# Attention by single heads, scores in batches over six banks, division off ScalarE

### Which function is being tuned?

```python
# x: [8, 4096, 1024], 16 heads of 64
xn = layernorm(x)
q, k, v = xn @ q_w, xn @ k_w, xn @ v_w            # split into heads
q = q * sigmoid(unity_scale)
scores = q k^T / 8, kept where (j % 4 == 0) or |i - j| <= 8
attn = (softmax(scores) @ v) @ o_w + o_b
x_prev = xn shifted by one row
xr = mu_r*xn + (1-mu_r)*x_prev;  xk = mu_k*xn + (1-mu_k)*x_prev
ffn = sigmoid(xr @ W_r.T) * (square(relu(xk @ W_k.T)) @ W_v.T)
out = x + attn + ffn
```

### Which lines change?

A step is now a pair of key groups of one head instead of one group of both heads: four steps of the even head, four of the odd, and the band, still nine a pair. So that the two matmuls of a step can again stand on the two halves of the array, the keys and queries are held a second time with the halves swapped (`ktw`, `qw`), by DMA. Score slots go round three pairs of banks (0 to 5), and the scores of two consecutive steps are issued together. Each head is weighed into bank 6, with the sums as 65th row; fills have bank 7 alone. The sums go to DRAM, are gathered for four pairs at a time, inverted on VectorE and read back spread over the rows; only the last pair divides on ScalarE. Fills are dealt out by the table `BESIDE`, and two output blocks of tile 6 are put behind the last pair. The order of VectorE and of the DMA issues follows.

```diff
-KINDS = ("g0", "band", "g1", "g2", "g3", "g4", "g5", "g6", "g7")
+KINDS = (("even", 0), ("band", 0), ("even", 2), ("even", 4), ("even", 6),
+         ("odd", 0), ("odd", 2), ("odd", 4), ("odd", 6))
+NBATCH = NSTEP // 2
+WEIGHED = (((-1, 5), (-1, 6), (-1, 7)), ((-1, "bo"), (-1, 8)), ((0, 0), (0, 2)), ((0, 3), (0, "be"), (0, 4)),
+           ((0, 5), (0, 6)), ((0, 7), (0, "bo"), (0, 8)), ((1, 0),), ((1, 2), (1, 3)), ((1, "be"), (1, 4)))
+BESIDE = (2, 5, 1, 3, 5, 3, 5, 4, 4)
...
+    def pair_fills(p):
+        t, pr = divmod(p, 8)
+        if t == 0:
+            return [q_fill(1, 2 * pr), q_fill(1, 2 * pr + 1)] if pr < 4 else []
+        if t == NT - 1:
+            return [o_fill(t - 1, j) for j in ((), (), (), (), (0, 1), (2, 3), (4, 5), ())[pr]]
+        first = q_fill(t + 1, 2 * pr) if pr < 4 else o_fill(t - 1, 2 * pr - 8)
+        return [first, first + 1]
+    def fill_bank(n):
+        return 6 + n % 2 if n < 8 else (n % 6 if n >= NFILL - 10 else 7)
...
+        def swap_queries(p):            # sync engine
...
+            for to, of in ((slice(0, 64), slice(64, 128)), (slice(64, 128), slice(0, 64))):
+                sp.dma_start(out=qw[p % 4][to, :], in_=qT[t % 2][of, pr * 512:(pr + 1) * 512]
+                             ).then_inc(qw_ld[p % 4], 16)
+        def store_sums(p):
+            sp.wait_ge(den_evac, 2 * p + 2)
+            sp.dma_start(out=den_scr[p], in_=den[p % 2][0:128:64, :]).then_inc(den_st[p % 2], 16)
+        def gather_sums(b):
...
+            sp.dma_start(out=sums[b % 2][0:32 * m, :],
+                         in_=den_scr[4 * b:4 * b + m].rearrange("a h (c j) -> (a h c) j", c=16)
+                         ).then_inc(sums_ld, 16)
+        def spread_inverse(b):
+            sp.wait_ge(inverted, b + 1)
...
+            for h in range(2):
+                sp.dma_start(out=recb[64 * h:64 * h + 64, :].rearrange("p (a q) -> p a q", a=4)[:, 0:m, :],
+                             in_=rec_scr[b, 0:m][:, h, :].partition_broadcast(64)).then_inc(recb_ld, 16)
...
-            v.tensor_copy(ava, bank(4)).then_inc(av_evac, 1)
-            v.tensor_copy(avb, bank(5)).then_inc(av_evac, 1)
+        def take_head(p, h):
...
+            v.tensor_copy(ua[p % 6][half, :], bank(6)[0:64, :]).then_inc(av_evac, 1)
+            if p == LAST:
+                return
...
+            v.tensor_copy(den[p % 2][64 * h:64 * h + 1, :], bank(6)[64:65, :]).then_inc(den_evac, 1)
+        def invert(b):
+            v.reciprocal(inverse[b % 2][rows, :], sums[b % 2][rows, :]).then_inc(inverted, 1)
+        def scale_heads(p):
...
+            v.tensor_mul(attnT[t % 2][:, c], ua[p % 6], factor).then_inc(attn_done, 1)
...
-            b = 2 * (n % 2)
+            b = 2 * (n % 3)             # scalar engine
...
-            if k == 2 and p >= 1:
-                divide(p - 1)
...
+                if kind == "even":      # scores
+                    pe.matmul(bank(b), keys[lower, 0:128], q[lower, :], start=True, stop=True)
+                    inst = pe.matmul(bank(b + 1), keys_w[upper, :], qw[p % 4][upper, :], start=True, stop=True)
+        def weigh(p, k):
+            if g == 0 and p + h >= 1:
+                pe.wait_ge(av_evac, 2 * p + h)
+                pe.wait_ge(den_evac, min(2 * p + h, 2 * LAST))
+            pe.wait_ge(e_done, 9 * p + k + 1)
+            for i in range(2):
+                inst = pe.matmul(bank(6)[0:65, :], vs[:, w:w + 65], moving, start=(g + i == 0), stop=(g + i == 7))
...
+        for j in range(NBATCH + 2):
+            period, b = divmod(j, 9)
+            if 1 <= j < NBATCH:
+                pe.wait_ge(e_done, 2 * j - 1)
+                scores(2 * j)
+                scores(2 * j + 1)
+            for which, k in WEIGHED[b]:
+                p = 2 * period + which
...
+                    weigh(p, k)
+            if j < NBATCH:
+                if b == 0:
+                    beside = chain.from_iterable(fill(n) for n in pair_fills(2 * period) + pair_fills(2 * period + 1))
+                for _ in range(BESIDE[b]):
+                    next(beside, None)
+        for n in range(NFILL - 10, NFILL):
+            for _ in fill(n):
+                pass
```

More of the change, by code:

```diff
@@ L6 @@
 from contextlib import ExitStack
+from itertools import chain
 F32 = mybir.dt.float32
@@ L84, in build_nc @@
     sig = [B[:, 10240 + i * 1024: 10240 + (i + 1) * 1024].bitcast(F32) for i in range(2)]
[L85 to L88, removed]
+    xnT = B[:, 12416:16512]
+    xk = B[:, 16512:20608]
+    xr = B[:, 20608:24704]
+    kact = B[:, 24704:28800]
     diff = kact
-    ktcst = B[:, 28672:31744]
-    vst = [B[:, 31744 + i * 1536: 31744 + (i + 1) * 1536] for i in range(3)]
-    xn = [B[:, 36352 + i * 1024: 36352 + (i + 1) * 1024] for i in range(2)]
@@ L93, in build_nc @@
[L93 to L94 removed]
+    ktcst = B[:, 28800:31872]
+    vst = [B[:, 31872 + i * 1040: 31872 + (i + 1) * 1040] for i in range(3)]
+    xn = [B[:, 34992 + i * 1024: 34992 + (i + 1) * 1024] for i in range(2)]
+    krel = [B[:, 37040 + i * 512: 37040 + (i + 1) * 512] for i in range(2)]
+    xf3 = [B[:, 38064 + i * 1040: 38064 + (i + 1) * 1040] for i in range(2)]
     wq, wo = wk, wv
[L97 removed]
@@ L105, in build_nc @@
+    ua += [wfr[:, 4096 + i * 1024: 4096 + (i + 1) * 1024].bitcast(F32) for i in range(2)]
+    qw = [wfr[:, 6144 + i * 512: 6144 + (i + 1) * 512] for i in range(4)]
     attnT = [wfv[:, 0:4096], wfv[:, 4096:8192]]
-    bandv = [B[:, 0:6144], B[:, 6144:12288]]
+    bandv = [B[:, 0:4160], B[:, 4160:8320]]
+    recb = B[:, 8320:12416].bitcast(F32)
     xnq = xnT
-    yio = [B[:, 20480 + i * 2048: 20480 + (i + 1) * 2048].bitcast(F32) for i in range(4)]
+    yio = [xr[:, i * 2048:(i + 1) * 2048].bitcast(F32) for i in range(2)]
@@ L109, in build_nc @@
+    last_yio = yio + [xnq[:, i * 2048:(i + 1) * 2048].bitcast(F32) for i in range(2)]
     masks = ktcst
-    bandk = [B[:, 31744:31744 + 3328], B[:, 36352:36352 + 3328]]
+    bandk = [B[:, 31872:31872 + 3328], B[:, 35200:35200 + 3328]]
+    bpm = [B[:, 38528 + i * 1024: 38528 + (i + 1) * 1024] for i in range(2)]
+    sums = [B[:, 40576 + i * 128: 40640 + i * 128].bitcast(F32) for i in range(2)]
+    inverse = [B[:, 40640 + i * 128: 40704 + i * 128].bitcast(F32) for i in range(2)]
+    lnd = B[:, 31872:32896].bitcast(F32)
@@ L112, in build_nc, with place @@
+    rec = B[:, 32896:33920].bitcast(F32)
+    den = [obrep[:, i * 512:(i + 1) * 512] for i in range(2)]
+    def place(p, k):
+        return (8 * p + (k - 1 if k else 0)) % 5
     ps = es.enter_context(nc.psum_tensor("ps", [128, 4096], F32))
@@ L138, in build_nc @@
     wq_ld, wo_ld, mask_ld, edge_set = sem("wq_ld"), sem("wo_ld"), sem("mask_ld"), sem("edge_set")
+    kw_ld = sem("kw_ld")
+    qw_ld = [sem(f"qw_ld{i}") for i in range(4)]
     xq_ld = sem("xq_ld")
@@ L183, in build_nc, with o_block, y_buffer, y_loaded @@
     NFILL = 16 * NT
[L185 to L193, removed]
-        if t == 0:
-            return first + pr, None
-        return (None, None) if pr == 0 else (first, first + 1) if pr == 1 else (first + pr, None)
+    def pair_fills(p):
+        t, pr = divmod(p, 8)
+        if t == 0:
+            return [q_fill(1, 2 * pr), q_fill(1, 2 * pr + 1)] if pr < 4 else []
[5 more added lines that the diff above has]
+        return 6 + n % 2 if n < 8 else (n % 6 if n >= NFILL - 10 else 7)
+    def o_block(t, j):
+        f, half = divmod(j, 2)
+        return (f + 2) % 4 if t == NT - 1 else f, half
+    LAST = NPAIR - 1
+    def y_buffer(t, f):
+        return last_yio[f] if t == NT - 1 else yio[f % 2]
+    def y_loaded(t, f):
+        if t == NT - 1 and f >= 2:
+            return y2_ld[f], 16
+        return y2_ld[f % 2], 16 * (2 * t + f // 2 + 1)
+    def y_stored(t, f):
+        if t == NT - 1 and f >= 2:
+            return o_st[f], 16
+        return o_st[f % 2], 16 * (2 * t + f // 2 + 1)
     def x_buffer(n):
@@ L279, in sync_program, with load_rows @@
             sp.wait_ge(y_st[i], 16 * 2 * NT)
-        for t in range(NT):
-            if t + 1 < NT:
+        def load_rows(t, f):
+            if t == NT - 1 and f >= 2:
+                sp.wait_ge(fill_ps, q_fill(NT - 1, 7) + 1)
+            elif 2 * t + f // 2 >= 1:
+                sp.wait_ge(o_st[f % 2], 16 * (2 * t + f // 2))
+            r = 4 * t + f
+            sp.dma_start(out=y_buffer(t, f), in_=y_scr[r * 128:(r + 1) * 128, :]).then_inc(y_loaded(t, f)[0], 16)
+        def store_sums(p):
+            sp.wait_ge(den_evac, 2 * p + 2)
+            sp.dma_start(out=den_scr[p], in_=den[p % 2][0:128:64, :]).then_inc(den_st[p % 2], 16)
@@ L282, in sync_program @@
+        for p in range(NPAIR):
+            t, pr = divmod(p, 8)
+            if p + 2 < NPAIR:
+                swap_queries(p + 2)
+            if 1 <= p <= LAST:
+                store_sums(p - 1)
+                if p % 4 == 0:
+                    gather_sums(p // 4 - 1)
+                elif p % 4 == 1 and p >= 5:
+                    spread_inverse(p // 4 - 1)
+            if pr == 2 and t + 1 < NT:
                 if t >= 1:
```

(210 more changed lines are left out.)

128 lines of the change are left out of this document (69 added, 59 removed).

### What did one profiled run look like?

One profiled execution on the slowest core, in us unless ns is written; L12 is line 12 of the kernel. 1 busy time (PEld: TensorE's weight loads), 2 busy tenths in 40 slices (PEclk: granted clock), 3 DMA queues, 4 the chain that ended last, 5 costly groups with the idle time before them and its releaser, 6 DMA issues.

```text
span 1399.6 us, 20687 instructions; the slowest of 8 cores (1393.5 to 1399.6 us)
## 1 busy us (share of the span) xinstructions
PE 1302.8 (93%) x6912; PEld 523.5 (37%) x6912; DVE 641.5 (46%) x965; ACT 878.5 (63%) x1168; POOL 127.7 (9%) x112
## 2 busy tenths in 40 slices
PE   2569999999999999996999999999999999999995
PEld 1234444444444444442333333333333333333332
DVE  6522838383838383442334444333344444333432
ACT  1222424242424242421999999999999999999991
POOL 3101111111212021121000000000000000000000
PEclk9889999999999999998999999999999999999998
DMA  8993424242525152653505014140141421402111
GB/s 193 187 172 105 163 87 181 84 184 78 189 73 195 59 209 78 145 184 113 106 1 153 31 56 128 61 152 31 46 138 46 126 73 46 137 31 91 61 46 75
DMA packets 58396, 151.09 MB, mean 108 GB/s; under 512 B 4420, under 2 KB 22852, under 8 KB 56248
## 3 DMA queue, kind: packets, MB, share of 16 engines
q1 hardware_dynamic: 40760, 101.53, 22.8%
q0 software_dynamic: 17536, 48.24, 13.2%
HBM read 106.76 MB, written 57.67 MB: 117 GB/s over the span
## 4 chain that ended last, share of the span: by engine, by line
PE 81%; ACT 7%; DMA 6%; issue 2%; another core or an unknown queue 1%; DVE 1%; POOL 1%; SPq 0%; ACTq 0%; DVEq 0%; POOLq 0%
PE ps L618 37%; PE ps L731 16%; PE ps L723 10%; PE ps L692 7%; PE ps L679 7%; ACT W L598 6%; DMA W<-v_w 3%; PE ps L745 1%; DMA B<-x 1%; PE ps L716 1%; PE ps L609 1%; DMA y_scr<-B 1%; ACT W L595 1%; DMA B<-xnT_scr 0%
## 5 line engine op out<-in xcount | busy, mean ns | idle before, releaser
L598 ACT ACTIVATE W<-ps 128x1024 bf16<-128x1024 f32 x512 | 501.8, 1025 | 15.4 <-PE ps L723 7.4
L618 PE MATMUL ps<-W,B 128*128 128x512 bf16 x1536 | 339.9, 383 | 29.4 <-DMA W<-v_w 14.1
L731 PE MATMUL ps<-W,vs 128*128 128x512 bf16 x1024 | 309.9, 384 | 1.5 <-ACT W L598 1.5
L618 PE MATMUL ps<-B,W 128*128 128x512 bf16 x1024 | 228.0, 381 | 5.4 <-DMA W<-k_w 5.4
L618 PEld LDWEIGHTS ps<-W,B 128*128 128x128 bf16 x1536 | 150.6, 98 | 213.3 <-issue 38.4
L484 DVE COPY W<-ps 128x512 f32<-128x512 f32 x64 | 44.3, 692 | 381.9 <-PE ps L731 381.9
L679 PE MATMUL ps<-B,W 128*128 128x512 bf16 x512 | 151.7, 389 | 9.6 <-DVE B L472 6.3
L692 PE MATMUL ps<-W 128*128 128x512 bf16 x512 | 151.2, 386 | 5.3 <-DVE W L492 5.3
L618 PEld LDWEIGHTS ps<-B,W 128*128 128x128 bf16 x1024 | 100.0, 98 | 124.6 <-issue 8.6
L574 ACT ACTIVATE B<-ps 128x512 f32<-128x512 f32 x64 | 38.2, 597 | 155.1 <-PE ps L618 143.6
L731 PEld LDWEIGHTS ps<-W,vs 128*128 128x128 bf16 x1024 | 63.6, 98 | 114.5 <-issue 93.5
(11 more groups left out here) (65 smaller groups left out, 998.6 us busy)
## 6 DMA issues: line engine op xcount, KB each, us to landing
B<-x SPq DMA_DIRECT2D x64, 512.0 KB, 6.2
y_scr<-B POOLq DMA_DIRECT2D x32, 512.0 KB, 3.4
B<-y_scr SPq DMA_DIRECT2D x32, 512.0 KB, 13.4
out<-B POOLq DMA_DIRECT2D x32, 512.0 KB, 2.9
B<-v_scr SPq DMA_DIRECT2D x30, 324.0 KB
v_scr<-B SPq DMA_DIRECT2D x24, 384.0 KB, 2.3
xnT_scr<-B SPq DMA_DIRECT2D x8, 1024.0 KB, 11.1
B<-xnT_scr SPq DMA_DIRECT2D x8, 1024.0 KB, 4.8
```

What stands on the lines that cost most here:

```text
L598: a.activation(pbuf[g % 4], src, AF.Exp).then_inc(e_done, 1)
L618: inst = pe.matmul(bank(group_bank(n)), weights(i), moving(i), start=(i == 0), stop=(i == 7))
L731: inst = pe.matmul(bank(4 + h), vs[:, g * 1536 + pr * 192 + 64 * h: g * 1536 + pr * 192 + 64 * h + 128], pbuf[g % 4][:, h * 512:(h + 1) * ...
```

### How fast was the old version?

| | |
|---|---|
| median of 3 runs | 1399.85 us (1399.39 to 1400.25) |
| the profiled execution: time, span of its slowest core | 1401.15 us, 1399.6 us |
| spans of the 8 cores | 1393.5 to 1399.6 us |
| busy: TensorE, VectorE, ScalarE, GpSimd | 93%, 46%, 63%, 9% |
| busy in 860 to 960 us: TensorE, VectorE, ScalarE | 100.00, 40.60, 95.60 us of 100 |
| granted clock in 860 to 960 us, in 640 to 660 us | 1.00, 0.83 |
| DMA: moved, mean | 151.09 MB, 108 GB/s |

### What did the forecast say?

ScalarE and TensorE were both tight at about 11 us a pair; TensorE would become the limit. 55 × 10.4 + 9 × 9.25 = 655 us against 706, plus 3 us at the end: 54 us less, 1346 us, range 1324 to 1370.

### Did it help?

Change in run time: +4.9%.

| | before | after |
|---|---|---|
| runs | 1399.39 to 1400.25 us | 1465.5, 1469.7 and 1471.3 us |
| ratio | 1 | 1.0493, 95% interval 1.0466 to 1.052 |
| span of the profiled slowest core | 1399.6 us | 1468.1 us |
| first score matmul starts | 655.4 us | 649.8 us |
| last pair weighed | 1367.6 us | 1419.6 us |

The account below looks back on a forecast made before the run.

Parts of the forecast that it names:

- What bounded the kernel before: Pairs at 11.03 us: ScalarE works nearly all of it (11.1 us) and TensorE is as tight, 0.1 us per 64/128-row change.
- the batches: TensorE's changes between 64-row and 128-row matmuls: batches halve from nine to 4.5 a pair, 1.9 us becoming 0.95.
- The rate that was started from: Kernel before, 700 to 1340 us: 58 pairs of heads in 640 us, 11.03 us each.
- the pairs without projections: Tiles 0 and 7: nine pairs have no projections and run at ScalarE's 9.2 to 9.3 us.
- its charge for the single bank: Before each next head: 1.4 us of VectorE copies against 1.2 to 1.7 us of cover, charged 0.3 us a pair.
- ScalarE's floor: Nine exponentials of 1.02 us and three division passes of 0.63 make 11.1 us; without 1.9 us of division, 9.2 us.
- help only together: Attention pairs: only halved batches (0.95 us off TensorE) and 1.9 us off ScalarE together help, not either one.
- The reciprocals' way through DRAM: Chain of small DMAs behind the reciprocals: waits for it and the single banks together put at 1.5 us a pair if slower.
- the forecast's case for a slower kernel: Waits for single banks and the reciprocals' DMA chain cost 1.5 us a pair, over 1.0 gained: 1425 us; slower, chance 0.05.
- The end: After the last pair: two projection blocks cover the last division, giving some 3 us more.

### Why was the prediction wrong?

The forecast was 1346 us (1324 to 1370), faster by 54 us; the kernel took 1465.5 to 1471.3 us, 4.9% slower. **The main cause is TensorE's idle time ahead of each head's first weighing matmul: one accumulator bank is held until VectorE has made two copies, and VectorE is itself held up by late reciprocals.** Between 760 and 1340 us TensorE idled 72.5 us ahead of its weighing matmuls, against 1.2 us in the 640 from 700 on before. With the copy of the sums and the wait for reciprocals both left out the kernel took 1349.3 us. That is 119.5 us for the two, against a loss of 69 (from 1399.8 to 1468.8, the means).

- **What bounded the kernel before: right for TensorE, not for ScalarE.** Both were said to be tight together at 11.0 to 11.1 us a pair, TensorE with 0.1 us for each change between 64-row and 128-row matmuls. These changes show. That changing the tiling mode drains TensorE is what the Trainium skill states (TensorEngine Tiling (Array Packing), Key Properties); the trace agrees, with a gap of 0.1 us each way. With the two costs left out a pair with projections took 10.40 us, TensorE idling 1.9 us in 48 pairs; with the batches undone on top of that, the two score steps issued apart again, it took 11.67 us and the kernel 1430.3 us. So the batches earn their time: 0.95 us a pair forecast, 1.27 between these two kernels, 0.9 of it seen as the changes themselves.
- **The rate that was started from: too low.** The 11.03 us a pair was a mean over pairs with and without projections (the fills that TensorE runs beside them). Pairs with them took 11.22 us, so that 10.40 is 0.82 less, and the forecast counted the pairs without projections as cheaper a second time. Without its charge for the single bank its sum would have given some 1330 us, and the kernel that is nearly free of that wait took 1349.3. That this lies so close to the forecast of 1346 is luck: the charge made up for the low rate.
- **ScalarE's floor: read from durations that overlap.** The prediction added nine exponentials of 1.02 us and three division passes to 11.1 us. ScalarE of after, then of before around a division:

```profile
902.16 1.94 ACT L743 ACTIVATE W<-ps 128x1024 bf16<-128x1024 f32 x2 [0.40 <-PE ps L876]
```

```profile
903.50 1.02 ACT L598 ACTIVATE W<-ps 128x1024 bf16<-128x1024 f32 x1
904.55 0.63 ACT L580 ACTIVATE W<-W 64x512 f32<-64x512 f32 x1
...
906.51 6.00 ACT L598 ACTIVATE W<-ps 128x1024 bf16<-128x1024 f32 x6
```

Two exponentials take 1.94 us, so the second starts 0.92 us after the first; from the one ahead of a division to the one behind it it is 3.01 us. An estimate from these is 8 × 0.92 + 3.01 = 10.4 us of ScalarE a pair, 0.8 less than the pair took. So it is not shown that batches and the division off ScalarE help only together, as the prediction held; by this estimate batches alone could have had most of the gain. Batches with the division kept on ScalarE were not run. The division off ScalarE, in this form and without batches, left the kernel at 1430.3 us, above the 1397.7 us of before beside it.
- **The wait for the single bank: the term that was mis-sized.** The prediction charged 0.3 us a pair, taking 1.4 us of copies against 1.2 to 1.7 us of cover. The copies did take 0.68 and 0.69 us. But from the end of issuing the last weighing to the next head's first matmul it was 1.99 us: 0.16 us until the matmul is through, 0.17 until VectorE starts, 0.72 and 0.69 for the copies, 0.25 until TensorE starts again. Three hand-overs, 0.6 us, had no term. The cover was 1.35 to 1.78 us, near the forecast, so that TensorE waits 0.21, 0.42 or 0.65 us at a head. With the reciprocals never waited for, these waits alone add up to 49.1 us in 580, 0.97 us a pair where 0.3 was charged. Leaving out the copy of the sums was worth 77 us with the late reciprocals in place and 63 us without them, 1.0 to 1.2 us a pair. With the copies kept and only the projection matmuls moved to the heads' ends, 36 us came back.
- **The reciprocals' way through DRAM: the step that was missing from the sum.** It stood only in the forecast's case for a slower kernel. The reciprocals are wanted some two pairs of heads after the sums, and yet they came late. VectorE goes through its instructions in the program's order: a multiplication that waited for its DMA, up to 6.2 us, held every copy behind it. VectorE was busy 44.53 us in the 100 from 860 us on, and still the cause. Moving these multiplications later in its order, at equal work, took the kernel from 1468.8 us (the mean of its three runs) to 1426.3. With the multiplications never waiting at all it took 1412.3 us.
- **The end: wrong sign.** Two projection blocks behind the last weighing were to save 3 us; it became 16 us longer, 48.5 us in place of 32.0, and was 32 us again with the wait for the reciprocals left out. The two blocks cover 3.6 us, but the last reciprocals need a longer way. The sync engine's timeline at the end of after:

```profile
1407.29 0.33 SPq L368 DMA_DIRECT2D B<-den_scr  x1
1407.70 20.20 SPq L356 DMA_DIRECT2D B<-y_scr  x4
1427.99 0.38 SPq L375 DMA_DIRECT2D rec_scr<-B  x1
1431.27 1.32 SPq L381 DMA_DIRECT2D B<-rec_scr  x2
```

The store of the last inverses is issued at 1427.99, behind four loads of rows that wait for their buffers, although VectorE's reciprocal ran at 1424.00. Then come 3.3 us until the store has landed and 6.9 us until the multiplications start (1438.18). TensorE's timeline of after, and the end of before, on the same scale:

```profile
1419.59 3.63 PE L845 MATMUL ps<-W 128*128 128x512 bf16 x16
1440.82 9.55 PE L845 MATMUL ps<-W 128*128 128x512 bf16 x31 [17.60 <-DVE W L635]
```

```profile
1372.92 16.17 PE L692 MATMUL ps<-W 128*128 128x512 bf16 x64 [5.27 <-DVE W L492]
```

17.6 us idle in place of 5.27, and then a lower clock: 31 matmuls in 9.55 us, 0.31 each, against 64 in 16.17, 0.25 each.
- **The forecast's own case for a slower kernel** named the mechanism (single banks and the DMA chain, 1.5 us a pair, 1425 us), with a chance of 0.05. Measured against the kernel without the two costs it was 12.05 - 10.40 = 1.65 us a pair on the profiled core, plus the end.

### What carries over to other kernels?

When an accumulator goes from two banks to one, write its hand-over as a chain with every gap in it, read from a like hand-over in the trace before, and set it against the work that the producer has between the last and the next use; a shortfall is paid at each turn, and dealing out independent matmuls to that place buys it back without touching the copies. Work that waits for a DMA must stand in an engine's order behind everything that another engine waits for; how idle that engine is on average says nothing. A rate is best taken from start to start, over stretches of one kind: durations can overlap, and a mean over two kinds hides both. And when a result takes the way through DRAM, look at the last group by itself, since there nothing covers it.

### What did the runs show of the hardware?

- Copying one row of 512 from PSUM took 686 ns, copying 64 rows of 512 took 684: the number of rows made no difference.
- A change between 64-row and 128-row matmuls costs about 0.1 us in each direction, for two score matmuls as for a whole batch. Splitting the batches cost 81 us in 64 pairs, more than these gaps add up to (0.9 us a pair, 58 us).
- An exponential over 1024 columns shows 1.02 us, but the next can start 0.92 us after it.
- After an idle time of 4.85 us score pairs started 0.40 us apart instead of 0.22, and after the 17.6 us at the end the granted clock was 0.73 on the mean of 1441 to 1451 us and 1.00 from 1451 to 1458. So a wait costs TensorE more than its length.
- The loads that spread the inverses over 128 rows took a median of 6.8 us to land and 9.1 at most; the small stores and gathers of the sums took a median of 1.8 and at most 3.4. The Trainium skill gives a DMA issued by GpSimd a fixed cost of about 2.0 us (DMA: Bandwidth & Descriptors, Anatomy of one DMA — SWDGE (gpsimd) path); the small ones here, issued by the sync engine, lie close to it.
